# Later gathers for the first keys, and the last three output chunks by halves

## The chip, the cores and the metric

The kernel runs on the 8 cores of one Trainium2 chip. Each core takes 4 of the 32 sequences and works alone; nothing is exchanged between cores. The time is device microseconds from the start of a launch to its end on the slowest core.

## The reference

Four stages are added to a residual stream `x` of shape (32, 32, 512): 32 sequences of 32 tokens. The fourth is attention over a paged cache and sets nearly all of the time.

```python
x = x + L0(x, A, B, itok_B_3_7)          # low rank, 8 adapters
x = x + L1(x, weight, itok_B_0_15)       # one of 16 512x512 matrices per sequence
x = x + L2(x, W, lora_A, lora_B, ...)    # 512x512 and a low-rank term
x = x + L3(x, ...)

# L3: D = 128, HQ = 32, HK = 8, 16 pages of 32 keys per sequence
q = rope(rmsnorm((x @ Wq.T).reshape(b, s, HQ, D), q_norm_w), pos)
k = rope(rmsnorm((x @ Wk.T).reshape(b, s, HK, D), k_norm_w), pos)
v = (x @ Wv.T).reshape(b, s, HK, D)
k_all = concat([k_cache[block_table], k]);  v_all = concat([v_cache[block_table], v])
scores = where(valid, q @ k_all.T * D ** -0.5, -1e30)
o = softmax(scores) @ v_all              # 4 query heads share a key head
return o.reshape(b, s, HQ * D) @ Wo.T    # Wo: (512, 4096)
```

All inputs and outputs are float32.

## The kernel before

A core holds its 128 tokens (4 sequences of 32). The engines' programs are written out by hand: a block for each engine, in the order of its queue, with semaphores between them.

*Projections.* The weights of the fourth stage come in blocks of 512 outputs, 1 MB each, numbered `m`: 0 and 1 are `Wk`, 2 and 3 `Wv`, 4 to 11 `Wq`, 12 to 19 `Wo`. SP issues their loads in this order. Blocks 0 to 3 and 8 to 19 go through a ring of four places (`w_in`), blocks 4 to 7 into `w_more`, which lies where the second sequence's caches come later. TensorE (PE) multiplies a block by the tokens in `project(m)`; VectorE (DVE), ScalarE (ACT) and GpSimd (POOL) normalise and rotate; PE transposes the result (`turn_qk`).

*Caches.* Keys and values of a sequence are gathered from memory by indirect DMAs in POOL's queue. The keys of sequence 0 come in two gathers of half the size (`k_pairs`, L369 to L372); before each, POOL waits until one weight block has landed (`block_ready(m)`). PE waits for both (`k_in[0]`, L926) in `turn_k(0)`, which stands between the projections of blocks 9 and 10. Behind the two gathers POOL's queue has the copies of the new keys (`place_new_keys`) and half of the rotation's additions (`add_halves`).

*Attention.* For each of the 32 pairs of a sequence and a key head, `turn_k`, `scores`, `turn_p` and `values` run on PE, staggered. Scores and output projection use a product of split numbers: a float32 operand is cut into a high and a low part (`..._hi`, `..._lo`), and three matmuls add high by high, high by low and low by high. The queries are kept as `qo_hi` and `qo_lo`, of shape [128, 8, 128, 4]: key head, token, and the 4 query heads that share it. A matmul's stationary operand in `scores` is `unit(q, s)`: 32 tokens by 4 heads of one key head, 128 numbers side by side. The attention's output takes the queries' place.

*Output projection.* 32 chunks `c`, one for each query head; `add_output(c)` (L990) does three matmuls of 512 columns into the one bank `SUM_BANK`, which already holds the residual. Its stationary operand is `o[:, q, :, h]`: 128 tokens of one head of the four, so every fourth number. The weights of `Wo` are split in the same way: the high part by ACT (`split_high`) or POOL, the low part (`split_w_low`, L263) by DVE or, for the last chunk of every eight, by POOL; `w_low_ready(pe, c)` waits for it.

*End.* When all 32 chunks are added, ACT copies `SUM_BANK` in two halves of 256 columns to `out_sb` (L564 to L567), and SP stores each half as soon as it is copied (L318 to L322).

In the profile most matmuls and weight loads carry L823, the helper `mm`; every matmul has a weight load (LDWEIGHTS, engine PEld) of its own.

Of the kernel before, what the change touches and what calls it, by code (L numbers as in the profile page):

```python
# [15 lines left out]
ALU = mybir.AluOpType  # L16
# [4 lines left out]
B_ALL, S, DM = 32, 32, 512  # L21
B = B_ALL // NCORES
T = B * S
KC = DM // P
HD = 128
HALF = HD // 2
HQ, HK = 32, 8
# [7 lines left out]
KB, VB, QB, OB = 2, 2, 8, 8  # L35
# [42 lines left out]
def build(nc, a, out):  # L78
    with ExitStack() as ctx:
# [3 lines left out]
        def sem(name):  # L83
            return ctx.enter_context(nc.semaphore(name))
# [25 lines left out]
        qo_hi, qo_lo = sb("qo_hi", [HK, T, REP], F32R), sb("qo_lo", [HK, T, REP], F32R)  # L110
        k_hi, k_lo = sb("k_hi", [2, KEYS], F32R), sb("k_lo", [2, KEYS], F32R)
        out_sb = r_out[:, 0]
# [4 lines left out]
        def place(name, shape, dt=F32):  # L117
# [34 lines left out]
        w_hi = place("w_hi", [2, BW], F32R)  # L152
# [3 lines left out]
        w_lo = place("w_lo", [2, BW], F32R)  # L156
# [8 lines left out]
        ps = ctx.enter_context(nc.psum_tensor("ps", [P, 8, 512], F32))  # L165

        L0_LOW, L0_OUT, L1_OUT, L1_TURN, L2_LOW, L2_OUT = 0, 1, 2, (3, 4), 5, (6, 7)
        PT_A, PT_B, O_BANK, SUM_BANK = 4, 5, 6, 7

        KT_BANK = [2] * 4 + [(3, 2)[s % 2] for s in range(4, UNITS)]  # L170
        PROJ = [m % 4 for m in range(NPRO - 4)] + [O_BANK, SUM_BANK, O_BANK, 3]
        TURN = [(PT_A, PT_B)[n % 2] for n in range(KB + QB - 2)] + [SUM_BANK] * 2


# [34 lines left out]
            sem("pt_copied"), sem("pv_done"), sem("o_hi_done"), sem("o_lo_done"))  # L209
        w_hi_pool, w_hi_done, w_lo_pool, w_lo_dve, y_done, y_copied = (  # L210
            sem("w_hi_pool"), sem("w_hi_done"), sem("w_lo_pool"), sem("w_lo_dve"), sem("y_done"), sem("y_copied"))

        block = ctx.enter_context(nc.Block())

# [3 lines left out]
        def chunk(c):  # L218
            return slice(512 * c, 512 * (c + 1))

        def seq(b):
            return slice(S * b, S * (b + 1))
# [102 lines left out]
        @block.gpsimd  # L325
        def _(pool):
            def gather(dst, table, rows, done):
                pool.indirect_dma_start(dst, None, table, bass.IndirectOffsetOnAxis(rows, 0)).then_inc(done, 16)  # L328

            nc.gpsimd.iota(positions[:], pattern=[[1, VCH], [VCH, P]], base=0, channel_multiplier=0).then_inc(numbered, 1)  # L330
            pool.wait_ge(idx_ready, 1)

            for h, (kcs, table) in enumerate(((slice(0, KC - 1), "l1_w"), (slice(KC - 1, KC), "l1_w_last"))):
                for b in range(B):
                    gather(w_exp[:, b, kcs].rearrange("p k n -> p (k n)"), a[table], e_idx[:, b:b + 1], exp_in[h])
            nc.gpsimd.memset(v_buf[0][:, VCH], 0.0).then_inc(v_padded, 1)
            pool.wait_ge(idx_ready, 2)

            def gather_keys(b):
                gather(k_buf[b][:].rearrange("p c n -> p (c n)"), a["k_rows"], kv_idx[:, b:b + 1], k_in[b])  # L340

            def gather_values(b):
                gather(v_buf[b % 2][:, 0:VCH].rearrange("p c n -> p (c n)"), a["v_rows"], kv_idx[:, b:b + 1], v_in[b])

            def split_high_ahead(c):

                q, part = c // KC, c % KC
                if c == 0:

                    pool.wait_ge(kt_done, HK)  # L350
                if part == 0:
                    pool.wait_ge(*block_ready(NPRO + q))
                nc.gpsimd.tensor_copy(w_hi[:, q % 2, chunk(part)], w_in[:, (NPRO + q) % WRING, chunk(part)]).then_inc(w_hi_pool, 1)

            def place_new_keys(s):

                b, k = s // HK, s % HK
                if s >= 2:

                    pool.wait_ge(s_done, s - 1)  # L360
                nc.gpsimd.tensor_copy(k_hi[:, s % 2, L:KEYS], kn_hi[:, k, seq(b)])
                nc.gpsimd.tensor_copy(k_lo[:, s % 2, L:KEYS], kn_lo[:, k, seq(b)]).then_inc(kn_placed, 1)


            pool.wait_ge(l1_done, 1)
            nc.gpsimd.memset(v_buf[1][:, VCH], 0.0).then_inc(v_padded, 1)

            pool.wait_ge(idx_ready, 3)
            for h, m in enumerate((KB + VB, KB + VB + 2)):  # L369

                pool.wait_ge(*block_ready(m))
                gather(k_buf[0][:, 2 * h:2 * h + 2].rearrange("p c n -> p (c n)"), a["k_pairs"], k0_idx[:, h:h + 1], k_in[0])  # L372
            pool.wait_ge(kn_lo_done, KB)
            place_new_keys(0)
            place_new_keys(1)
            for n in range(4, KB + QB):
                pool.wait_ge(roped, n + 1)
                add_halves(nc.gpsimd, n)
                if n == 6:
                    gather_values(0)  # L380
                elif n == 7:

                    pool.wait_ge(proj_done, 2 * WRING)
                    gather_keys(1)
                elif n == 8:
                    place_new_keys(2)
                    place_new_keys(3)
            place_new_keys(4)
            gather_values(1)
            for s in range(5, UNITS):  # L390
                if HK + 5 <= s < HK + 5 + AHEAD:

                    pool.wait_ge(p_normed, s - 3)
                    split_high_ahead(s - HK - 5)
                elif s >= SPLIT_FROM:
                    if s == SPLIT_FROM:

                        pool.wait_ge(kt_done, SPLIT_FROM)
                    pool.wait_ge(p_normed, s - 3)
                    split_w_low(pool, nc.gpsimd, s - SPLIT_FROM, w_lo_pool)  # L400
                place_new_keys(s)
                if s == 6:
                    pool.wait_ge(rn_done, KB + QB)
                    gather_keys(2)
                elif s == HK + 4:

                    pool.wait_ge(pv_done, HK)
                    gather_values(2)
                elif s == 2 * HK - 1:

                    pool.wait_ge(kt_done, 2 * HK)
                    gather_keys(3)
                elif s == 2 * HK + 4:
                    pool.wait_ge(pv_done, 2 * HK)
                    gather_values(3)
            for c in range(AHEAD, OB * KC):
                if on_pool[c]:
                    split_w_low(pool, nc.gpsimd, c, w_lo_pool)

        @block.scalar  # L420
        def _(act):
# [11 lines left out]
            for r in range(1, P // R2):  # L433
                ins = nc.scalar.copy(w2b[R2 * r:R2 * (r + 1)], w2b[0:R2])
            ins.then_inc(w2b_copied, 1)
            act.wait_ge(l1_done, 1)
            for h in range(2):
                cols = slice(DM // 2 * h, DM // 2 * (h + 1))
# [3 lines left out]
            def square(n):  # L442
# [6 lines left out]
                for h in range(REP):  # L449
                    if n or h:  # L450

                        act.wait_ge(sq_done, REP * n + h)
                    nc.scalar.activation(sq_out[:], ps[:, PROJ[m], tile(h)], ACT.Square,  # L453
                                         accum_out=stat[:, n % 2, SQ, h:h + 1]).then_inc(sq_done, 1)
# [106 lines left out]
            for c in range(AHEAD, OB * KC):  # L561
                split_high(c)

            act.wait_ge(y_done, OB)  # L564
            for h in range(2):
                cols = slice(DM // 2 * h, DM // 2 * (h + 1))
                nc.scalar.copy(out_sb[:, cols], ps[:, SUM_BANK, cols]).then_inc(y_copied, 1)  # L567

        @block.vector
        def _(dve):  # L570
# [245 lines left out]
            for c in range(OB * KC):  # L816
                if not on_pool[c]:
                    split_w_low(dve, nc.vector, c, w_lo_dve)

        @block.tensor  # L820
        def _(pe):
            def mm(o, lhsT, rhs, start, stop):
                return nc.tensor.matmul(o, lhsT, rhs, start=start, stop=stop)  # L823
# [11 lines left out]
            for kc in range(KC):  # L835
                ins = mm(ps[:, L0_LOW, 0:T], w0b[:, kc], x_t[:, kc], kc == 0, kc == KC - 1)
# [3 lines left out]
            for oc in range(KC):  # L840
                ins = mm(ps[:, L0_OUT, tile(oc)], w0a[:, tile(oc)], low[:], True, True)
# [4 lines left out]
            for kc in range(KC):  # L846
# [4 lines left out]
                for b in range(B):  # L851
                    ins = mm(ps[seq(b), L1_OUT], x_t[:, kc, seq(b)], w_exp[:, b, kc], kc == 0, kc == KC - 1)
            ins.then_inc(l1_done, 1)
            for h in range(2):
                pe.wait_ge(l1_copied, h + 1)
                for n in range(2):
                    ins = nc.tensor.transpose(ps[:, L1_TURN[h], tile(n)], l1_tok[:, tile(2 * h + n)], ident)  # L857
# [8 lines left out]
            for kc in range(KC):  # L866
                ins = mm(ps[R2 * kc:R2 * (kc + 1), L2_LOW, T:2 * T], w2a[:, kc, P:N2 * R2], x_t[:, kc], True, True)
            ins.then_inc(l2_low_done, 1)
            pe.wait_ge(w2_in, 16)
            for h in range(2):  # L870
# [6 lines left out]
                for n in range(2):  # L877
                    ins = mm(ps[:, L2_OUT[h], tile(n)], w2b[:, tile(2 * h + n)], low[:], False, n == 1)
# [111 lines left out]
            def add_output(c):  # L990

                q, h = c // KC, c % KC
                if h == 0:
                    pe.wait_ge(o_lo_done, HK * (B - 1) + q + 1)
                w_low_ready(pe, c)
                for n, (o, w) in enumerate(((qo_hi, w_hi), (qo_hi, w_lo), (qo_lo, w_hi))):
                    ins = mm(ps[:, SUM_BANK], o[:, q, :, h], w[:, q % 2, chunk(h)], False, c == HQ - 1 and n == 2)
                if h == KC - 1:
                    ins.then_inc(y_done, 1)

            turn_k(0)
            project(NPRO - 2, amid=lambda: turn_qk(6))
# [28 lines left out]
            values(UNITS - 2)  # L1031
            add_output(2)
            values(UNITS - 1)
            for c in range(3, HQ):
                add_output(c)


# [64 lines left out]
```

## Time and profile before

| | |
|---|---|
| time, median of 3 runs | 203.48 us (203.27 to 203.59) |
| profiled execution, its own time | 204.38 us |
| its span on the slowest core, core 7 | 202.6 us |
| spans of the 8 cores | 199.3 to 202.6 us |
| PE busy | 181.7 us (90%), 1156 matmuls |
| weight loads (PEld) | 149.9 us (74%), 1156 |
| DVE, ACT, POOL busy | 125.6, 115.3, 59.6 us |
| DMA | 45.41 MB, mean 224 GB/s |

The span runs from the first to the last instruction of a core; the time has some more around it. The profile names its engines PE, PEld, DVE, ACT, POOL and SP; with a q behind it, it is an engine's sequencer or a DMA issued there. "Idle before" is the time that an engine stood still ahead of an instruction, with what ended it behind the arrow. Matmuls are pipelined, and their ends are modelled: starts are safer than durations.

### The profile page before, as it was taken

To read this page: it belongs to the slowest core of one execution; us is meant where nothing else is said; L and a number is where in the kernel's file an instruction comes from. 1 tells how busy PE (TensorE), PEld (TensorE's weight loads), DVE (VectorE), ACT (ScalarE), POOL (GpSimd) and SP (SyncE) were. 2 spreads that over 40 slices of the span, in tenths; PEclk is the share of its full clock that TensorE was granted. 3 is DMA by queue.
4 is the path that set the end of the run, shared out by engine and by line. 5 is a ranking of instruction groups with operands and counts; after the bars stand their busy time and mean duration, and the time that the engine had idled before them with its cause. 6 is when DMAs were issued, how large, how long until landed. Compare 5 with 4: busy or idle time off the path is not lost.

```text
span 202.6 us, 3468 instructions; the slowest of 8 cores (199.3 to 202.6 us)
## 1 busy us (share of the span) xinstructions
PE 181.7 (90%) x1156; PEld 149.9 (74%) x1156; DVE 125.6 (62%) x342; ACT 115.3 (57%) x307; POOL 59.6 (29%) x119
## 2 busy tenths in 40 slices
PE   4430989999997999999999999999999999999993
PEld 3420248444442556699999999999999999999993
DVE  1061024191499689999886787877877786247770
ACT  2006010352456477788876777777778776548761
POOL 4760010001122244470401524440366440002220
PEclk9999999999999999999999999999999999999999
DMA  3999899999999947978698895517324934006501
GB/s 75 298 314 309 255 281 311 335 340 346 303 315 327 349 117 256 265 309 294 218 291 281 264 336 188 236 26 265 152 97 136 353 70 183 3 0 205 209 0 52
DMA packets 6768, 45.41 MB, mean 224 GB/s; under 512 B 960, under 2 KB 1472, under 8 KB 2912
## 3 DMA queue, kind: packets, MB, share of 16 engines
q1 hardware_dynamic: 4416, 24.13, 36.6%
q0 software_dynamic: 2192, 20.97, 30.7%
q8 instruction: 9, 0.15, 0.3%
q10 hardware_dynamic: 144, 0.10, 0.2%
q14 instruction: 7, 0.06, 0.1%
HBM read 44.41 MB, written 0.26 MB: 221 GB/s over the span
## 4 chain that ended last, share of the span: by engine, by line
PE 72%; DMA 21%; issue 2%; POOL 1%; DVE 1%; ACT 1%; ACTq 0%; DVEq 0%
PE ps L823 56%; DMA w_in<-in_l_w 14%; PE ps L966 8%; PE ps L938 7%; DMA w_exp<-in_l_w,e_idx 7%; POOL w_exp L328 1%; PE ps L919 1%; DMA ids<-in_ids 1%; DVE sm L721 1%; ACT pr L495 0%; ACT k_hi L486 0%; PE ps L857 0%; DVE x_t L618 0%; ACT l_tok L439 0%; ACT r_out L567 0%
## 5 line engine op out<-in xcount | busy, mean ns | idle before, releaser
L823 PE MATMUL ps<-pt,v_buf 128*128 128x128 f32 x320 | 41.0, 275 | 0.0
L823 PEld LDWEIGHTS ps<-pt,v_buf 128*128 128x128 f32 x320 | 38.2, 192 | 0.2 <-issue 0.2
L757 DVE TENSOR_TENSOR k_lo<-ps,k_hi 128x512 fp32r<-128x512 f32 x32 | 22.1, 690 | 16.5 <-ACT k_hi L486 16.5
L823 PE MATMUL ps<-w_in,x_t 128*128 128x512 f32 x64 | 29.1, 594 | 1.4 <-DMA w_in<-in_l_w 1.4
L504 ACT COPY pt<-ps 128x640 f32<-128x640 f32 x32 | 22.2, 692 | 9.5 <-PE ps L966 9.5
L263 POOL TENSOR_TENSOR w_lo<-w_in,w_hi 128x512 fp32r<-128x512 f32 x11 | 14.5, 1320 | 38.7 <-ACT w_hi L521 27.8
L495 ACT ACTIVATE pr<-sm,sm_min 128x544 f32<-128x544 f32 x32 | 24.1, 753 | 0.1
L453 ACT ACTIVATE sq_out<-ps 128x128 f32<-128x128 f32 x40 | 11.1, 278 | 22.8 <-PE ps L823 21.8
L721 DVE CUSTOM_DVE_ANT_0 sm<-ps,mask 128x544 f32<-128x544 f32 x32 | 22.9, 716 | 1.0 <-issue 0.5
L966 PE MATMUL ps<-consts_sb,pr 128*128 128x128 f32 x160 | 22.7, 272 | 0.0
L823 PE MATMUL ps<-k_hi,qo_hi 128*128 128x288 f32 x64 | 21.7, 339 | 0.8 <-DVE sm_min L721 0.7
L823 PEld LDWEIGHTS ps<-w_in,x_t 128*128 128x128 f32 x64 | 11.5, 190 | 13.3 <-issue 11.0
L938 PE MATMUL ps<-consts_sb,k_buf 128*128 128x128 f32 x128 | 19.1, 273 | 0.0
L486 ACT CAST k_hi<-ps 128x512 fp32r<-128x512 f32 x32 | 18.4, 574 | 0.9 <-PE ps L938 0.7
L823 PE MATMUL ps<-k_lo,qo_hi 128*128 128x288 f32 x64 | 18.5, 289 | 0.0
L966 PEld LDWEIGHTS ps<-consts_sb,pr 128*128 128x128 f32 x160 | 18.3, 140 | 0.2
L823 PE MATMUL ps<-k_hi,qo_lo 128*128 128x288 f32 x64 | 18.4, 287 | 0.0
L510 ACT CAST qo_hi<-ps 128x128 fp32r<-128x128 f32 x32 | 8.5, 266 | 14.6 <-PE ps L823 14.6
L733 DVE TENSOR_SCALAR pr<-pr,row_inv 128x544 f32<-128x544 f32 x32 | 16.1, 503 | 1.1
L938 PEld LDWEIGHTS ps<-consts_sb,k_buf 128*128 128x128 f32 x128 | 15.0, 141 | 1.2 <-DVE k_lo L757 0.6
L263 DVE TENSOR_TENSOR w_lo<-w_in,w_hi 128x512 fp32r<-128x512 f32 x21 | 13.3, 693 | 3.6 <-ACT w_hi L521 3.6
L521 ACT CAST w_hi<-w_in 128x512 fp32r<-128x512 f32 x24 | 13.1, 618 | 3.8 <-PE ps L823 3.8
(102 smaller groups left out, 319.6 us busy)
## 6 DMA issues: line engine op xcount, KB each, us to landing
w_in<-in_l_w SPq DMA_DIRECT2D x16, 1024.0 KB, 11.3
w_more<-in_l_w SPq DMA_DIRECT2D x4, 1024.0 KB, 22.6
w<-in_l_w SPq DMA_DIRECT2D x1, 1024.0 KB, 8.4
v_buf<-v_tok SPq DMA_DIRECT2D x4, 128.0 KB, 15.3
w2a<-in_l_a SPq DMA_DIRECT2D x1, 320.0 KB, 6.7
x_t<-in_x_t SPq DMA_DIRECT2D x1, 256.0 KB, 2.8
w0b<-in_l_b SPq DMA_DIRECT2D x1, 256.0 KB, 5.4
w0a<-in_l_a SPq DMA_DIRECT2D x1, 256.0 KB, 5.8
```

The lines of the kernel that those rows point to most:

```text
L263: ops.tensor_tensor(w_lo[:, q % 2, chunk(part)], w_in[:, (NPRO + q) % WRING, chunk(part)], w_hi[:, q % 2, chunk(part)].bitcast(F32), ALU.s ...
L453: nc.scalar.activation(sq_out[:], ps[:, PROJ[m], tile(h)], ACT.Square, accum_out=stat[:, n % 2, SQ, h:h + 1]).then_inc(sq_done, 1)
L486: nc.scalar.copy(k_hi[:, s % 2, 0:L], ps[:, KT_BANK[s]]).then_inc(k_hi_done, 1)
L495: nc.scalar.activation(pr[:, s % 2, 0:KEYS], sm[:, s % 2], ACT.Exp, bias=sm_min[:, s % 2:s % 2 + 1], scale=-1.0, accum_out=row_sum[:, s % ...
L504: nc.scalar.copy(pt[:, s % 2], ps[:, PT_A:PT_B + 1].rearrange("p b n -> p (b n)")[:, 0:KPAD]).then_inc(pt_copied, 1)
L521: nc.scalar.copy(w_hi[:, q % 2, chunk(part)], w_in[:, m % WRING, chunk(part)]).then_inc(w_hi_done, 1)
L721: nc.vector.tensor_tensor_reduce(out=sm[:, p], in0=ps[:, 0:2].rearrange("p b n -> p (b n)")[:, SC:SC + KEYS], in1=mask[:, b % 2], scale=-S ...
L733: nc.vector.tensor_scalar(pr[:, p, 0:KEYS], pr[:, p, 0:KEYS], row_inv[:, p:p + 1], None, ALU.mult).then_inc(p_normed, 1)
L757: nc.vector.tensor_tensor(k_lo[:, s % 2, 0:L], ps[:, KT_BANK[s]], k_hi[:, s % 2, 0:L].bitcast(F32), ALU.subtract).then_inc(k_lo_done, 1)
L823: return nc.tensor.matmul(o, lhsT, rhs, start=start, stop=stop)
L938: ins = nc.tensor.transpose(ps[:, KT_BANK[s], tile(c)], k_buf[b][:, c, tile(k)], ident)
L966: ins = nc.tensor.transpose(o, pr[:, s % 2, tile(c)], ident)
```

## The change

Two edits that don't depend on one another. In POOL's queue the two key gathers of sequence 0 wait for weight blocks 6 and 7, in place of 4 and 6. In the output projection the last three chunks (29 to 31) are done in two rounds of 256 columns: first the left half of all three, into `SUM_BANK` as before, then the right half, which starts afresh in bank 0 (`END_BANK`). ACT copies the left half after the first round; DVE copies the right half of `SUM_BANK` meanwhile and adds bank 0 to it after the second round. The two stores by SP stay.

```diff
+        END_BANK, ENDS = 0, 3
...
+        y_half, y_end = sem("y_half"), sem("y_end")
...
             pool.wait_ge(idx_ready, 3)
-            for h, m in enumerate((KB + VB, KB + VB + 2)):
+            for h, m in enumerate((6, 7)):
 
                 pool.wait_ge(*block_ready(m))
                 gather(k_buf[0][:, 2 * h:2 * h + 2].rearrange("p c n -> p (c n)"), a["k_pairs"], k0_idx[:, h:h + 1], k_in[0])
...
-            act.wait_ge(y_done, OB)
-            for h in range(2):
-                cols = slice(DM // 2 * h, DM // 2 * (h + 1))
-                nc.scalar.copy(out_sb[:, cols], ps[:, SUM_BANK, cols]).then_inc(y_copied, 1)
+            act.wait_ge(y_half, 1)
+            nc.scalar.copy(out_sb[:, 0:DM // 2], ps[:, SUM_BANK, 0:DM // 2]).then_inc(y_copied, 1)
...
+            end = slice(DM // 2, DM)
+            dve.wait_ge(y_copied, 1)
+            nc.vector.tensor_copy(out_sb[:, end], ps[:, SUM_BANK, end]).then_inc(y_end, 1)
+            dve.wait_ge(y_half, 2)
+            dve.wait_ge(y_end, 1)
+            nc.vector.tensor_tensor(out_sb[:, end], out_sb[:, end], ps[:, END_BANK, end], ALU.add).then_inc(y_copied, 1)
...
-                for n, (o, w) in enumerate(((qo_hi, w_hi), (qo_hi, w_lo), (qo_lo, w_hi))):
-                    ins = mm(ps[:, SUM_BANK], o[:, q, :, h], w[:, q % 2, chunk(h)], False, c == HQ - 1 and n == 2)
+                for o, w in ((qo_hi, w_hi), (qo_hi, w_lo), (qo_lo, w_hi)):
+                    ins = mm(ps[:, SUM_BANK], o[:, q, :, h], w[:, q % 2, chunk(h)], False, False)
...
+            def add_last_outputs():
+
+                q = OB - 1
+                for half, bank in enumerate((SUM_BANK, END_BANK)):
+                    for c in range(HQ - ENDS, HQ):
+                        if half == 0:
+                            w_low_ready(pe, c)
+                        h = c % KC
+                        cols = slice(512 * h + DM // 2 * half, 512 * h + DM // 2 * (half + 1))
+                        for n, (o, w) in enumerate(((qo_hi, w_hi), (qo_hi, w_lo), (qo_lo, w_hi))):
+                            ins = mm(ps[:, bank, DM // 2 * half:DM // 2 * (half + 1)], o[:, q, :, h], w[:, q % 2, cols],
+                                     half == 1 and c == HQ - ENDS and n == 0, c == HQ - 1 and n == 2)
+                    ins.then_inc(y_half, 1)
...
-            for c in range(3, HQ):
+            for c in range(3, HQ - ENDS):
                 add_output(c)
+            add_last_outputs()
```

## Rows read from the trace of the kernel before

**Rows 1.** Spans of the cores, with their mean granted TensorE clock.
```profile
core 0: 201.8 us, clock 1.000
...
core 7: 202.6 us, clock 1.000
```

**Rows 2.** The span of core 7 in 40 slices, busy share in tenths.
```profile
PE   4430989999997999999999999999999999999993
...
DMA  3999899999999947978698895517324934006501
```

**Rows 3.** Chain of waits, core 7: start, us, what.
```profile
37.88 27.86 DMA w_in<-in_l_w
```

**Rows 4.** Timeline of PE, core 7, projections: start, us, instruction, idle before.
```profile
65.78 1.98 PE L823 MATMUL ps<-w_in,x_t 128*128 128x512 f32 x4 [1.44 <-DMA w_in<-in_l_w]
...
73.63 0.60 PE L938 MATMUL ps<-consts_sb,k_buf 128*128 128x128 f32 x4
```

**Rows 5.** Timeline of PE, core 0, the same stretch.
```profile
64.66 1.88 PE L823 MATMUL ps<-w_in,x_t 128*128 128x512 f32 x4
66.81 0.66 PE L919 MATMUL ps<-consts_sb,r_out 128*128 128x128 f32 x4 [0.27 <-DVE r_out L699]
```

**Rows 6.** Timeline of core 7, its end: PE, ACT, SP.
```profile
197.23 0.39 PE L823 MATMUL ps<-w_hi,qo_hi 128*128 128x512 f32 x1
...
199.11 0.39 PE L823 MATMUL ps<-w_hi,qo_lo 128*128 128x512 f32 x1
199.53 0.65 ACT L567 COPY r_out<-ps 128x256 f32<-128x256 f32 x2 [3.39 <-PE ps L823]
...
200.34 0.42 SPq L321 DMA_DIRECT2D out<-r_out  x1
```

**Rows 7.** Timeline of POOL, core 7, around the two key gathers.
```profile
46.47 0.96 POOL L328 DMA_INDIRECT k_buf<-in_k_pairs,k_idx  x1 [18.70 <-DMA w_more<-in_l_w]
51.77 0.95 POOL L328 DMA_INDIRECT k_buf<-in_k_pairs,k_idx  x1 [4.35 <-DMA w_more<-in_l_w]
59.74 0.40 POOL L361 CAST k_hi<-kn_hi 128x32 fp32r<-128x32 f32 x1 [7.02 <-DVE kn_lo L751]
```

**Rows 8.** Core 7: block 7's issue, its us to landing, the second gather's.
```profile
28.58 0.69 SPq L310 DMA_DIRECT2D w_more<-in_l_w  x1
...
w_more<-in_l_w SPq DMA_DIRECT2D x1, 1024.0 KB, 30.5
...
k_buf<-in_k_pairs,k_idx POOLq DMA_INDIRECT x1, 14.2
```

**Rows 9.** A stretch of core 7; last but one is the DMA share.
```profile
70.00:74.00 4.00, 4.00 (x16) 2.04 (x15) 3.11 (x8) 2.69 (x12) 1.00 (x2) 1.00 0.72 192
```

**Rows 10.** Groups of weight loads by form, core 7: busy us, mean ns, idle before.
```profile
L823 PEld LDWEIGHTS ps<-k_hi,qo_hi 128*128 128x128 f32 x64 | 12.1, 189 | 1.8 <-issue 1.6 <-DVE k_lo L757 0.2
...
L823 PEld LDWEIGHTS ps<-w_hi,qo_hi 128*128 128x128 f32 x32 | 9.9, 310 | 0.0
```

**Rows 11.** Timeline of the weight loads, core 7: scores, then output projection.
```profile
169.14 0.19 PEld L823 LDWEIGHTS ps<-k_hi,qo_hi 128*128 128x128 f32 x1 [0.33 <-issue]
169.25 0.19 PEld L823 LDWEIGHTS ps<-k_lo,qo_hi 128*128 128x128 f32 x1
...
171.55 0.31 PEld L823 LDWEIGHTS ps<-w_hi,qo_hi 128*128 128x128 f32 x1
171.77 0.34 PEld L823 LDWEIGHTS ps<-w_lo,qo_hi 128*128 128x128 f32 x1
```

**Rows 12.** Timeline of PE, core 7: matmuls of 256 columns in the scores.
```profile
169.76 0.28 PE L823 MATMUL ps<-k_lo,qo_hi 128*128 128x256 f32 x1
169.88 0.28 PE L823 MATMUL ps<-k_hi,qo_lo 128*128 128x256 f32 x1
```

**Rows 13.** Group of DVE additions with an operand in PSUM, core 7.
```profile
L618 DVE TENSOR_TENSOR x_t<-x_t,ps 128x256 f32<-128x256 f32 x4 | 1.6, 419 | 13.8 <-PE ps L857 11.5 <-PE ps L823 2.3
```

**Rows 14.** Timeline of POOL, core 7: the low part of the last chunk.
```profile
196.22 1.43 POOL L263 TENSOR_TENSOR w_lo<-w_in,w_hi 128x512 fp32r<-128x512 f32 x1 [4.20 <-ACT w_hi L521]
```

## The prediction

> **What bounds the kernel now.** I read the spans of the cores first. The time is that of the slowest core; core 7 needs 202.6 us, 0.8 us more than core 0, the next one, at an equal granted clock [rows 1]. The slices say that TensorE (PE) is busy almost without a break from the fifth slice on, and that the DMA engines are full, or nearly, from the second to the fourteenth [rows 2]. So two places are left where something other than matrix work can set the end: transfers that arrive late in the first third, and what lies behind the last matmul.
>
> The chain of waits of core 7 shows the first: for 27.86 us it hangs on one load of a weight block, issued at 37.88, landed at 65.74 [rows 3]. That is projection block 8, and in the timeline PE stands idle for 1.44 us ahead of its first matmul [rows 4]. Core 0 doesn't have this wait; its PE goes straight into block 8 and then waits 0.27 us for the rotated queries of VectorE (DVE), ahead of a transposition [rows 5]. A core rid of the 1.44 us would meet the same 0.27, so about 1.2 us of core 7 can be won at most, and 0.8 us of the slowest core's span, as core 0 comes next.
>
> The second is the end. The output projection runs without a gap to its last matmul, which starts at 199.11; ScalarE (ACT) copies two halves from 199.53 on, 0.65 us together, and the second store is issued at 200.34: 1.23 us behind the last matmul's start [rows 6].
>
> **Part 1, the gathers.** The two gathers of sequence 0's keys stand in the queue of GpSimd (POOL) and are let go by blocks 4 and 6, at 46.47 and 51.77 [rows 7]; now blocks 6 and 7 shall let them go. Blocks 5 and 6 landed within those 5.3 us, 2.65 us each. Block 7 landed at 28.58 + 30.5 = 59.1, so it needed 7.3 us, and block 8 then 6.6 us: the gathers shared the engines with them [rows 3, 7, 8]. With the first gather issued at about 51.8, and some microseconds to go before its bytes flow, block 7 has the engines to itself and lands some 3 us behind block 6, at 54.8. Block 8, at the shared pace of 6.6 us, then lands at 61.4. PE wants it at 64.34 (65.78 less 1.44). So the wait on core 7 goes.
>
> What is late next are the keys. From the first gather's issue to the second one's landing it took 51.77 + 14.2 - 46.47 = 19.5 us [rows 7, 8]; from 51.8 on this gives 71.3. PE transposes the first keys at 73.63 [rows 4], without its wait at 72.4, so 1.1 us remain. Blocks 9 to 11 lose what block 8 gains, but the bytes are the same and the engines are down to 0.72 of full from 70 us on [rows 9]; I cost that at nothing, and without this cover a block would be late by up to the 2.65 us that one takes. POOL's own part is the two issues of 0.96 and 0.95 us. Behind the second one it idles 7.02 us until DVE has made the low part of the new keys [rows 7]; an issue 3 us later stays inside that, and even one at 59.1 would push the copies behind it by 0.3 us only.
>
> Worth of part 1: between nothing (the slowest core of a run has no such wait, as core 0 here) and 0.8 us. The median of the runs shown, 203.48, tells which end is nearer. The profiled execution took 204.38 for its span of 202.6, so 1.78 lie outside the span; the median less 1.78 is 201.7, which is core 0's span, not core 7's. So in the timed runs the slowest core probably waits little for block 8. I take 0.2.
>
> **Part 2, the last three chunks by halves.** Nine matmuls of 512 columns become eighteen of 256. The columns are the same, but each matmul has a weight load of its own in the profile, so there are nine more loads, and here lies the cost. A load of 128x128 shows 189 ns in the scores but 310 in the output projection [rows 10]. The operand differs: the scores read the four heads of a group side by side, the output reads one head out of four, every fourth element. How fast such loads follow one another the timeline of the loads tells. In the scores the second begins 0.11 behind the first; in the output projection 0.22 behind it [rows 11]. The 512-column matmuls hide that, as they start 0.235 apart (197.23 to 199.11 in eight steps) [rows 6]. Those of 256 columns can't: in the scores, with the quick loads, they start 0.12 apart [rows 12], so here the load of 0.22 sets the pace.
>
> One step is bounded, then, by 0.12 (the load is hidden after all) and 0.235 (no quicker than now). I take 0.22, since the row with the same operand shows it. From the first start of chunk 29 to the last start of all it is 1.88 us now; afterwards 17 steps of 0.22 are 3.74, so 1.86 more (with the bounds 2.04 and 4.00, so 0.16 and 2.12 more).
>
> By the Trainium skill (TensorE: Matmul & The Clock Gate, section "LDWEIGHTS (loading the stationary operand)") a load's time goes by its columns alone, some 107 ns for 128 of them. The scores' 0.11 agrees with that rule and the output projection's 0.22 doesn't; by the rule the 1.86 would be 0.16. Against the change speaks the Trainium skill on reads that go to another 16-byte line each time, which pay a penalty (SBUF — State Buffer, section "Door 1: The DMA port swizzle (why `[64,N]` ≈ `[32,N]`)"). Every fourth float is such a read, and by this rule the sum goes with the 0.22.
>
> What is won behind the last matmul: the left half's copy and store, and DVE's copy of the old right half, now run under the right half's nine matmuls, 2.0 us against 0.33 for the one copy and about 0.42 for the other; bare, DVE's copy would cost its 0.42. Nothing else is queued behind the new waits of ACT and DVE, and SP has only the two stores. After the last matmul DVE's addition stays. A 256-column matmul shows 0.28 us against 0.39 for 512, DVE or ACT begins 0.03 later (I allow up to 0.13), and an addition of 128x256 with one operand in PSUM took 0.42 [rows 6, 12, 13]. With 0.03 to SP's issue that makes 0.76 to 0.86 from the last start to the second store, in place of 1.23: 0.37 to 0.47 won, and I take 0.42. The store itself stays as it is. Chunk 31's low part comes from POOL at 196.22 + 1.43 = 197.65 [rows 14]; that chunk now begins six steps behind 197.23, at 198.55, or at 197.95 with quick steps, so PE doesn't wait for it.
>
> Part 2 in sum: 1.86 - 0.42 = 1.44 us longer, on every core. Against the profiled execution, core 0 comes to 203.2 and core 7 to 202.6 - 1.2 + 1.44 = 202.8, so 205.0 with the 1.78 outside. Against the median: 203.48 + 1.44 - 0.2 = **204.7**.
>
> **Rivals.**
> A, my forecast (chance 0.70): the strided loads pace the halves. With steps of 0.22 to 0.235 (1.39 to 1.75 longer) and part 1 worth 0.8 to 0, its own range is 204.1 to 205.2.
> B, the other side (0.10): the loads hide behind 256 columns, as in the scores. Part 2 then gives 0.16 - 0.47 = -0.31, with part 1 203.0. Part 2 by itself turns from loss to gain below a step of 0.135 (17 x 0.135 = 1.88 + 0.42). For it speaks that a recorded load is longer than the time it holds up the next (189 against 110 ns); against it, that 310 less the same 79 is 231, and that 0.22 was seen. The Trainium skill's rule on load times, cited above, would give this time.
> C (0.10): the keys come too late. If block 7 still needed until 59.1, the gather behind it would land at 59.1 + 14.2 = 73.3, 0.9 behind 72.4, and PE would wait: 205.6 if that is the core that sets the end. Against it: block 7 was slow because of the gather that no longer runs beside it. It decides once the second landing passes the end of the matmuls ahead of the first key transposition.
> D (0.10): the slowest core of the timed runs does wait for block 8, and the 0.9 us between median and profiled execution are the profiler's. Part 1 then gives 0.8 and the time is 204.1; with the cheapest steps and the full 1.2 us it is 203.7, no change.
>
> **How the numbers follow.** A difference under 0.2% (0.4 us) can't be told from none for this kernel. A, C and most of D are slower by more than that: 0.83. B is faster by 0.5: 0.10. The cheap end of D is no change: 0.07. The range leaves out B and the far ends of C and D: 203.6 to 205.5.
>
> **What would show it.** Right: in the last stage eighteen 128x256 matmuls start about 0.22 apart, each with a weight load of some 0.31, and cover 3.7 us instead of 1.9; DVE's addition follows the last, and the second store is issued 0.8 behind that matmul's start; the key gathers are issued at about 51.8 and 54.8 and landed by 71; no core waits for block 8. Wrong: steps near 0.12 and an earlier end (B); PE idle ahead of the first key transposition (C); a time near 204.1, with no other change in the trace than these (D).

## The result, and the profile after

The changed kernel takes 204.94 us (median of 4 runs, 204.62 to 205.15) against 203.45 (203.27 to 203.59) for the kernel before on the same chip. The ratio is 1.0061, its 95% interval 1.0041 to 1.0082: 1.24 us slower (0.83 to 1.67); the medians lie 1.49 apart, inside that interval. The forecast was 204.7, between 203.6 and 205.5. Ratios, intervals and mean spans below leave out three executions in which the cores of one die were granted a clock of 0.83 to 0.89 and the time came to over 229 us.

The profiled execution took 204.94 us. The spans of its cores, with the mean granted clock:

```profile
core 0: 202.9 us, clock 1.000
...
core 2: 203.1 us, clock 1.000
...
core 7: 202.2 us, clock 0.998
```

Core 7 is 0.4 us shorter than in [rows 1] and no longer the last. Core 0 is 1.1 us longer and, with core 2, sets the end. The slices of core 2, busy share in tenths, have the pattern of [rows 2]: matrix work almost without a break.

```profile
PE   3430989999999999999999999999999999999994
...
DMA  6999799999999929989598777319153832007401
```

**The end.** The timeline of core 2, the last matmuls and what follows them (start, us, instruction, idle before):

```profile
195.89 0.40 PE L830 MATMUL ps<-w_hi,qo_lo 128*128 128x512 f32 x1
196.13 0.28 PE L830 MATMUL ps<-w_hi,qo_hi 128*128 128x256 f32 x1
196.24 0.40 PE L830 MATMUL ps<-w_lo,qo_hi 128*128 128x256 f32 x1
196.34 0.33 PEld L830 LDWEIGHTS ps<-w_hi,qo_lo 128*128 128x128 f32 x1
196.48 0.40 PE L830 MATMUL ps<-w_hi,qo_lo 128*128 128x256 f32 x1
196.58 0.33 PEld L830 LDWEIGHTS ps<-w_hi,qo_hi 128*128 128x128 f32 x1
...
198.31 0.37 ACT L567 COPY r_out<-ps 128x256 f32<-128x256 f32 x1 [3.27 <-PE ps L830]
198.72 0.42 DVE L822 COPY r_out<-ps 128x256 f32<-128x256 f32 x1 [3.31 <-ACT r_out L567]
...
199.98 0.40 PE L830 MATMUL ps<-w_hi,qo_lo 128*128 128x256 f32 x1
200.41 0.42 DVE L825 TENSOR_TENSOR r_out<-r_out,ps 128x256 f32<-128x256 f32 x1 [1.27 <-PE ps L830]
200.86 0.34 SPq L323 DMA_DIRECT2D out<-r_out  x1
```

The first of the eighteen halves starts at 196.13, the last at 199.98: 17 steps in 3.85 us, where nine whole matmuls spanned 1.88 [rows 6]. The first step is 0.11, since its weight load had run under the last 512-column matmul. The sixteen others are 0.234 each, and so are the weight loads behind one another (196.34, 196.58). The half has half the columns and no shorter step. ACT and DVE have copied their halves by 199.14, long before the last matmul. From its start to the second store it is 0.88 us in place of 1.23. From the first start to the second store: 200.86 - 196.13 = 4.73 against 200.34 - 197.23 = 3.11 [rows 6], 1.62 more. Taken on to the end of the span, the same stretch is 6.86 us on the mean of the eight cores against 5.37 before, 1.49 more: from its issue to the end of the span the second store takes 2.13 us in place of 2.26.

The groups of weight loads by form, core 2, repeat [rows 10] (busy us, mean ns, idle before): 189 ns where the four heads lie side by side, 312 where one out of four is read.

```profile
L830 PEld LDWEIGHTS ps<-k_hi,qo_hi 128*128 128x128 f32 x64 | 12.1, 189 | 1.8 <-issue 1.6 <-DVE k_lo L757 0.2
...
L830 PEld LDWEIGHTS ps<-w_hi,qo_hi 128*128 128x128 f32 x35 | 10.9, 312 | 0.0
```

**The gathers.** POOL's queue on core 7, against [rows 7]:

```profile
51.77 0.96 POOL L330 DMA_INDIRECT k_buf<-in_k_pairs,k_idx  x1 [24.80 <-DMA w_more<-in_l_w]
54.09 0.95 POOL L330 DMA_INDIRECT k_buf<-in_k_pairs,k_idx  x1 [1.36 <-DMA w_more<-in_l_w]
59.00 0.40 POOL L363 CAST k_hi<-kn_hi 128x32 fp32r<-128x32 f32 x1 [3.96 <-DVE kn_lo L751]
```

and PE on the same core, against [rows 4, 5]:

```profile
63.45 1.88 PE L830 MATMUL ps<-w_in,x_t 128*128 128x512 f32 x4
65.59 0.66 PE L926 MATMUL ps<-consts_sb,r_out 128*128 128x128 f32 x4 [0.27 <-DVE r_out L699]
...
71.68 0.60 PE L945 MATMUL ps<-consts_sb,k_buf 128*128 128x128 f32 x4
```

Block 7 lands 2.3 us behind block 6. Block 8, issued at 37.09, lands 20.0 us later, at 57.1. The copies of the new keys still wait for DVE, PE goes into block 8 without a wait, and the 0.27 us for the rotated queries that core 0 had before now stands on core 7. No core's PE waits for block 8. The keys are closer than that looks. On core 0 the first gather is issued at 52.18, the second needs 17.5 us from its issue at 54.68 and lands at 72.2. Its POOL, its landing and its PE:

```profile
52.18 0.96 POOL L330 DMA_INDIRECT k_buf<-in_k_pairs,k_idx  x1 [24.38 <-DMA w_more<-in_l_w]
54.68 0.95 POOL L330 DMA_INDIRECT k_buf<-in_k_pairs,k_idx  x1 [1.54 <-DMA w_more<-in_l_w]
...
k_buf<-in_k_pairs,k_idx POOLq DMA_INDIRECT x1, 17.5
...
72.45 0.60 PE L945 MATMUL ps<-consts_sb,k_buf 128*128 128x128 f32 x4
```

The first key transposition starts 0.27 us behind the landing. On core 5 the second gather is issued at 53.52 and needs 17.7 us, to 71.2:

```profile
69.39 1.88 PE L830 MATMUL ps<-w_in,x_t 128*128 128x512 f32 x4
71.29 0.66 PE L945 MATMUL ps<-consts_sb,k_buf 128*128 128x128 f32 x4
```

From the four projection matmuls to the first key transposition it is 1.90 us here and 1.72 on cores 0 and 7 (70.73 to 72.45, 69.96 to 71.68). So the keys hold PE up by 0.18 us on core 5, whose span of 201.8 us ends 1.3 ahead of core 2's.

### The profile page after: what moved, and what is told of

Same layout as the page of the kernel before. It is cut to its first block, busy times and chain, and to the rows that moved or that the text cites. A ratio compares the mean times of both kernels' runs of the same rounds, so it can differ in the third digit from the quotient of the medians.

```text
span 203.1 us, 3488 instructions; the slowest of 8 cores (201.3 to 203.1 us)
## 1 busy us (share of the span) xinstructions
PE 184.1 (91%) x1165; PEld 152.0 (75%) x1165; DVE 127.3 (63%) x344; ACT 115.0 (57%) x306; POOL 59.7 (29%) x119
## 4 chain that ended last, share of the span: by engine, by line
PE 64%; DVE 3%; issue 1%; ACT 0%; DVEq 0%; ACTq 0%
PE ps L830 48%; PE ps L973 8%; PE ps L945 7%; PE ps L926 1%; DVE sm L721 1%; DVE r_out L699 1%; DVE qo_lo L745 1%; DVE stat L680 0%; DVE r_cos L669 0%; ACT k_hi L488 0%; ACT pr L497 0%; DVE r_out L825 0%; DVE stat L677 0%; DVE stat L685 0%; DVE r_sin L669 0%
```

## The experiments

The theory: part 2 costs what the strided weight loads cost, and part 1 is worth nothing that can be measured, because the slowest core of a timed run did not wait for block 8. Its rivals: the sum comes about otherwise (the gathers cost something and the halves less; or part 1 gains its 0.8 and part 2 costs over 2), or the halves are slow for another reason than the stride (the second bank, the split of a chunk, the copies).

Every ratio below is against the kernel before on the same chip.

### Each part alone

The gathers alone, in the kernel before:

```diff
-            for h, m in enumerate((KB + VB, KB + VB + 2)):
+            for h, m in enumerate((6, 7)):
```

> The kernel before with the gathers behind blocks 6 and 7 and nothing else. My theory: no core waits for block 8 any more, but the slowest core of a timed run rarely did, so the time is 0 to 0.8 us shorter, likeliest 0.2 (203.3). Rival (block 8 sits on the slowest core of every run): 0.8 to 1.2 us shorter, 202.3 to 202.7. Rival (keys late): PE idle ahead of the first key transposition, time equal or longer.

Measured: 202.95 against 202.98 us, ratio 0.9995 (0.9985 to 1.0005). In us that is a gain of 0.1, between a gain of 0.3 and a loss of 0.1. The mean of the eight cores' spans is 0.11 longer (from 0.01 shorter to 0.23 longer). Its trace has no wait for block 8 on any core, so the gathers do what they were to do, and the time doesn't follow. This excludes the 0.8 of rival D for these runs. There may have been little to win in them: the kernel before was not traced beside them, and the next kernel, with the same early gathers, shows a single wait of 0.28 us. That a wait like the 1.44 of [rows 4] did not set the end in the runs of the result either rests on their median. Of every timed execution in these experiments 1.76 to 1.89 us lie outside the slowest span, so the 1.78 that the prediction took off is close to a constant, and the slowest span in the timed runs there must have been near 201.7.

The halves alone, with the gathers back behind blocks 4 and 6 in the changed kernel:

```diff
-            for h, m in enumerate((6, 7)):
+            for h, m in enumerate((KB + VB, KB + VB + 2)):
```

> The kernel before with the last three chunks by halves, and the gathers where they were. My theory: eighteen steps of 0.23 and an end 0.4 us shorter, so 1.4 to 1.8 us longer than before: 204.9 to 205.3. Rival (the loads hide and the loss of the change comes from the gathers): 0.3 us shorter than before, 203.1.

Measured: 204.44 against 202.98, ratio 1.0076 (1.0061 to 1.0090), 1.54 us slower (1.24 to 1.83). The whole loss is in the halves, and the trace's 1.62 lies inside the interval. One core, core 7, waits 0.28 us for block 8.

### The same halves with quick loads

The attention's output of the last key head, which chunks 28 to 31 read, is laid down one head after another (`side_hi`, `side_lo`) in place of token by token with the four heads side by side. The matmuls, their number, banks and order stay as they are; only the stationary operand's stride goes from four floats to one. Places that nothing uses any more by then (`x_t`, half of `r_out`) are taken for it, in the changed kernel:

```diff
+        def o_to(high, s):
+            if s % HK < HK - 1:
+                return unit(qo_hi if high else qo_lo, s)
+            return side(high)[:, :, seq(s // HK)].rearrange("p h t -> p t h")
...
+        def o_head(high, q, h):
+            return side(high)[:, h] if q == HK - 1 else (qo_hi if high else qo_lo)[:, q, :, h]
...
-                nc.scalar.copy(unit(qo_hi, s), ps[:, O_BANK, 0:P]).then_inc(o_hi_done, 1)
+                nc.scalar.copy(o_to(True, s), o_from(s)).then_inc(o_hi_done, 1)
...
-                            ins = mm(ps[:, bank, DM // 2 * half:DM // 2 * (half + 1)], o[:, q, :, h], w[:, q % 2, cols],
+                            ins = mm(ps[:, bank, DM // 2 * half:DM // 2 * (half + 1)], o_head(o, q, h), w[:, q % 2, cols],
```

> The changed kernel, but the attention output of the last key head lies one head after another, so the stationary operands of chunks 28 to 31 are 128 numbers side by side. Same matmuls, same number of loads. My theory (the stride of the operand makes the load slow): loads of 0.19, steps of 0.12 over the eighteen matmuls, 2.0 us in place of 3.85, so about 1.8 us shorter than the changed kernel and 0.3 to 0.6 shorter than the kernel before: 202.9 to 203.2. Rival (a 256-column matmul in this stage costs 0.23 whatever its load, for its moving operand or the engines beside it): steps stay at 0.23 and the time at 204.9.

Measured: 202.59 against 202.98, ratio 0.9984 (0.9970 to 0.9999): a little faster than the kernel before, by an interval that just leaves out 1. The mean of the eight cores' spans is clearer: 0.40 us shorter (0.25 to 0.54). The timeline of core 3 at its end:

```profile
195.41 0.28 PE L850 MATMUL ps<-w_hi,side_hi 128*128 128x256 f32 x1
195.53 0.28 PE L850 MATMUL ps<-w_lo,side_hi 128*128 128x256 f32 x1
...
197.44 0.28 PE L850 MATMUL ps<-w_hi,side_lo 128*128 128x256 f32 x1
197.75 0.42 DVE L845 TENSOR_TENSOR r_out<-r_out,ps 128x256 f32<-128x256 f32 x1 [0.25 <-PE ps L850]
198.21 0.34 SPq L343 DMA_DIRECT2D out<-r_out  x1
```

and its weight loads by form, the two operands side by side:

```profile
L850 PEld LDWEIGHTS ps<-w_hi,side_hi 128*128 128x128 f32 x7 | 1.3, 190 | 0.0
...
L850 PEld LDWEIGHTS ps<-w_hi,qo_hi 128*128 128x128 f32 x28 | 8.7, 309 | 0.0
```

The 17 steps take 2.03 us, 0.12 each, and a load is 190 ns where its neighbour with the stride is 309. First start to second store: 2.80 us against 3.11 before, 0.31 less, and the ratio says 0.32 less (0.02 to 0.61). Bank, split and copies were the same as in the changed kernel, so the cause lies in how the operand is stored. It is its stride and not the other place in memory: `qo_hi` itself, read side by side in the scores, loads in 189 ns [rows 10].

Is the gain the halves', or do quick loads help by themselves? Two kernels tell. The side layout in the kernel before, with its 512 columns:

```diff
-                for n, (o, w) in enumerate(((qo_hi, w_hi), (qo_hi, w_lo), (qo_lo, w_hi))):
-                    ins = mm(ps[:, SUM_BANK], o[:, q, :, h], w[:, q % 2, chunk(h)], False, c == HQ - 1 and n == 2)
+                for n, (o, w) in enumerate(((True, w_hi), (True, w_lo), (False, w_hi))):
+                    ins = mm(ps[:, SUM_BANK], o_head(o, q, h), w[:, q % 2, chunk(h)], False, c == HQ - 1 and n == 2)
```

> The kernel before (512 columns to the end, gathers behind blocks 4 and 6), but with the attention output of the last key head laid one head after another, so chunks 28 to 31 have quick loads. My theory: matmuls of 512 columns hide the slow load already, so twelve steps get at most 0.005 to 0.02 us shorter, and the time is that of before within 0.2 us. Rival (the slow load paces the 512-column matmuls too): steps near 0.12 less load time, 0.5 us or more shorter than before.

Measured: 202.94 against 203.11, ratio 0.9994 (0.9982 to 1.0006). Its core 1, first and last matmul of the last four chunks:

```profile
195.39 0.39 PE L843 MATMUL ps<-w_hi,side_hi 128*128 128x512 f32 x1
...
197.91 0.39 PE L843 MATMUL ps<-w_hi,side_lo 128*128 128x512 f32 x1
```

Eleven steps of 0.229 in place of 0.235 [rows 6]: 512 columns need 0.229 by themselves, and the strided load of 0.234 just exceeds them, so it already set the pace in the kernel before. Over four chunks that makes 0.07 us. And the side layout with the halves, the gathers back behind blocks 4 and 6:

```diff
-            for h, m in enumerate((6, 7)):
+            for h, m in enumerate((KB + VB, KB + VB + 2)):
```

> The changed kernel with the quick loads of the side layout and the gathers back behind blocks 4 and 6. My theory (the gathers are worth nothing on the slowest core): the same time as with the later gathers, 0.3 us shorter than before within 0.2 us. Rival (the gathers pay once the end is shorter): up to 0.8 us longer than with the later gathers.

Measured: 202.53 against 203.11, ratio 0.9973 (0.9957 to 0.9989), 0.55 us faster (0.22 to 0.87); the 0.1 to 0.5 that I expected lie mostly inside the interval, the 0.55 just above them. It is the fastest kernel here by its ratio, though its interval overlaps that of the version with the later gathers: a second sign that these are worth nothing that can be measured.

### More loads, fewer loads

Each half of the changed kernel cut once more, 36 matmuls of 128 columns:

```diff
-                            ins = mm(ps[:, bank, DM // 2 * half:DM // 2 * (half + 1)], o[:, q, :, h], w[:, q % 2, cols],
-                                     half == 1 and c == HQ - ENDS and n == 0, c == HQ - 1 and n == 2)
+                            for part in range(2):
+                                at_ = DM // 2 * half + P * part
+                                ins = mm(ps[:, bank, at_:at_ + P], o[:, q, :, h], w[:, q % 2, 512 * h + at_:512 * h + at_ + P],
+                                         half == 1 and c == HQ - ENDS and n == 0 and part == 0, c == HQ - 1 and n == 2 and part == 1)
```

> The changed kernel with each of the eighteen matmuls of 256 columns cut into two of 128, with the strided operand loaded for each: thirty-six matmuls over the same columns. My theory (the strided load paces them, whatever the columns): thirty-six steps of 0.23, so 35 steps of 8.1 us in place of 3.85, some 4.2 us longer than the changed kernel: 208.7 on the scale where before is 203.0. Rival (a fixed time for 256 columns): the steps shrink with the columns, to 0.12 or so, and the time stays that of the changed kernel within 0.5 us.

Measured: 208.39 against 203.11, ratio 1.0264 (1.0243 to 1.0285), 5.36 us slower. The timeline of core 7 has two matmuls to a row:

```profile
195.42 0.46 PE L830 MATMUL ps<-w_hi,qo_hi 128*128 128x128 f32 x2
195.71 0.63 PE L830 MATMUL ps<-w_lo,qo_hi 128*128 128x128 f32 x2
...
203.18 0.67 PE L830 MATMUL ps<-w_hi,qo_lo 128*128 128x128 f32 x2
```

From 195.71 to 203.18 there are 16 pairs of 0.467, so 0.2335 for a matmul with a quarter of the columns. The columns have no part in it: with the strided operand, the count of loads sets the time.

One chunk by halves in place of three:

```diff
-        END_BANK, ENDS = 0, 3
+        END_BANK, ENDS = 0, 1
```

> The changed kernel with the last chunk alone by halves (ENDS = 1): three loads added in place of nine, and nothing else is other. My theory (the cost goes by the loads): six steps in place of three, 0.58 us more, and the copies of the right half no longer hidden, so the end gains 0.2 in place of 0.37: 0.3 to 0.4 us longer than before. Rival (the cost is that of the second bank or of the hand-over to DVE, whatever the number of loads): 1.3 to 1.6 us longer, as in the changed kernel.

Measured: 203.10 against 203.11, ratio 1.0004 (0.9990 to 1.0018), 0.08 us slower (from 0.20 faster to 0.37 slower). A cost of three chunks whatever their number is excluded. The 0.3 to 0.4 I expected reaches beyond the interval's upper end, so the slowest core leaves the size open. The mean of the eight cores' spans, which hangs less on which core comes last, is 0.37 us longer (0.22 to 0.53), as expected. Its trace, core 7:

```profile
196.94 0.28 PE L830 MATMUL ps<-w_hi,qo_hi 128*128 128x256 f32 x1
...
197.99 0.40 PE L830 MATMUL ps<-w_hi,qo_lo 128*128 128x256 f32 x1
198.13 0.42 DVE L822 COPY r_out<-ps 128x256 f32<-128x256 f32 x1 [3.32 <-ACT r_out L567]
198.66 0.42 DVE L825 TENSOR_TENSOR r_out<-r_out,ps 128x256 f32<-128x256 f32 x1
199.10 0.34 SPq L323 DMA_DIRECT2D out<-r_out  x1
```

Five steps take 1.05 us in place of two of 0.235. DVE's copy is no longer covered, it starts behind the last matmul, and the store comes 1.11 us after that matmul's start, hardly better than the 1.23 before. From the first start to the second store 2.16 us; before, the same chunk took 1.23 + 0.47 = 1.70. That is 0.46 more; taken on to the end of the span, on the mean of the eight cores, 4.26 in place of 3.96, 0.30 more.

### The gathers one block later still

Rival C said that the keys can come too late. In the kernel before:

```diff
-            for h, m in enumerate((KB + VB, KB + VB + 2)):
+            for h, m in enumerate((7, 8)):
```

> The kernel before with the gathers behind blocks 7 and 8. In the changed kernel the last gather landed 0.2 to 2.3 us ahead of the first key transposition, and here each gather is let go some 3 us later than there. My theory: the keys come too late, PE stands idle ahead of the first key transposition for 1 to 4 us, and the time is 0.5 to 4 us longer than before. Rival (the keys have room): no idle time there and the time of the kernel with blocks 6 and 7.

Measured: 204.27 against 202.98, ratio 1.0068 (1.0046 to 1.0089), 1.4 us slower (0.9 to 1.8). Five of the eight cores wait ahead of the first key transposition, from 0.32 us (core 2) to 2.18 (core 5, which sets the end):

```profile
73.23 0.66 PE L938 MATMUL ps<-consts_sb,k_buf 128*128 128x128 f32 x4 [2.18 <-DMA k_buf<-in_k_pairs,k_idx]
```

The wait also costs behind itself. In the windows of this core (window, us, then busy us of PE, PEld, DVE, ACT and POOL with their counts, granted clock, DMA share and GB/s) the clock stands near 2.4 GHz before, falls to 0.56 of it behind the idle time, near the level of 1.2 GHz, and comes back:

```profile
66.00:71.00 5.00, 5.00 (x15) 2.10 (x13) 4.42 (x11) 2.66 (x12) 2.14 (x4) 1.00 0.99 327
...
73.70:77.00 3.30, 3.30 (x8) 1.34 (x7) 1.05 (x2) 0.59 (x1) 2.37 (x3) 0.56 0.85 258
77.00:80.00 3.00, 3.00 (x14) 2.04 (x14) 1.45 (x5) 1.06 (x4) 0.00 (x0) 0.92 1.05 306
```

So one block later is enough for C to happen; with blocks 6 and 7, in the trace of the changed kernel, it took 0.18 us of core 5 alone.

### The traces against the times

The stretch runs from the first start of chunk 29 (for one chunk by halves, of chunk 31). To the second store it is read from one core, against 3.11 us before (1.70 for one chunk); to the end of the span it is the mean of the eight cores, against 5.37 (3.96). All are changes in us, with 95% intervals where they are measured.

| kernel | stretch to the second store | stretch to the end of the span | time, measured | mean of the eight spans, measured |
|---|---|---|---|---|
| changed kernel | 4.73 - 3.11 = +1.62 | +1.49 | +1.24 (0.83 to 1.67) | not on record |
| halves alone | | +1.47 | +1.54 (1.24 to 1.83) | +1.38 (1.16 to 1.60) |
| quick loads, halves, later gathers | 2.80 - 3.11 = -0.31 | -0.45 | -0.32 (-0.61 to -0.02) | -0.40 (-0.54 to -0.25) |
| quick loads, halves, old gathers | | -0.42 | -0.55 (-0.87 to -0.22) | -0.51 (-0.65 to -0.36) |
| quarters | 204.34 - 195.42 - 3.11 = +5.81 | +5.67 | +5.36 (4.94 to 5.79) | +5.57 (5.10 to 6.05) |
| one chunk by halves | 2.16 - 1.70 = +0.46 | +0.30 | +0.08 (-0.20 to 0.37) | +0.37 (0.22 to 0.53) |

(The second store of the quarters is issued at 204.34.) The second store's issue misses 0.1 to 0.2 us that the store itself gains. Taken to the end of the span, the stretch accounts for every measured change, of the slowest core and of the mean, within its interval.

## Why the prediction came close, step by step

*The strided loads pace the halves* (rival A): shown. Alone, part 2 costs 1.54 us; with the stride taken out it gains; cut again, it costs in step with the number of loads. The size of one step was off a little: I took 0.22 from one pair of loads [rows 11], it is 0.234, near the upper bound of 0.235, and the 512 columns of before did not quite hide it, as they need only 0.229. A pair of loads seen while others start up is a poorer price than the mean of a run of them. The 17 steps cost 1.97 more, not 1.86.

*What is won at the end*: sized too large, 0.42 for 0.35, and outside the bounds of 0.37 to 0.47. I had taken the 0.28 us of a 256-column matmul from the scores [rows 12], that is, behind quick loads. Behind a strided load the same shape shows 0.40, and DVE starts 0.43 after the matmul's start. With quick loads it starts 0.31 after it and the store comes after 0.77, as worked out. Against that, the store, which I took to stay as it is, came 0.13 shorter, and no run tells why. To the end of the span 0.47 is won on the mean of the eight cores (3.49 from the last matmul's start before, 3.02 after).

*Part 2 in sum*: 1.44 forecast, 1.49 in the traces to the end of the span, 1.54 measured alone. The mechanism held, but that the sums are so close is luck: the steps were 0.11 too cheap and the end 0.07 too generous, and the 0.13 of the store, which stood nowhere in the sum, made up for most of it. It is luck too that the whole change was forecast as 1.24 and the ratio gives 1.24; the medians give 1.49.

*Part 1*: the gathers were issued as forecast (on core 7 at 51.8 and 54.1, on core 0 at 52.2 and 54.7) and no core waited for block 8. The landing of block 8 was sized wrong: on core 7 it came at 57.1, 3 us behind block 7, and not at 61.4: I had priced it at the shared pace of 6.6 us. The worth of 0.2 lies within the measured gain of 0.1 (from a loss of 0.1 to a gain of 0.3). What decided was to set the profiled core 7 against the median: by it, the 1.44 us of waiting [rows 4] were no part of the timed runs' end.

*The keys*: this step failed, as it took core 7's rows for all cores. I had the keys at 71.3 with 1.1 us to spare. On core 7 that was near: 70.8, with 0.9 to spare. On core 0 they landed at 72.2 with 0.27 to spare, since the first gather was issued 0.4 later and the second landed 20.0 us behind that issue in place of 19.5; on core 5 they came 0.18 us too late. It cost the time nothing here, but a chance of 0.10 for C rested on a margin that was not there on every core; the gathers one block later showed the cost of it.

*The rivals.* B, hidden loads, is excluded for this operand by the halves alone; with quick loads it is what happens. The Trainium skill (TensorE: Matmul & The Clock Gate, section "LDWEIGHTS (loading the stationary operand)") prices a load by its columns alone. The runs agree where the 128 numbers lie side by side (steps of 0.12) and not at every fourth (0.234); there the measurement decides. C happened on core 5 alone and did not reach the end. D falls with the gathers alone as far as their runs go; for the runs of the result there are their median and the whole change against it: 0.8 gained would have left 1.49 - 0.8 = 0.69 us of loss, below the interval from 0.83 on.

What stays open: why the second store ends sooner behind its issue, and whether a wait like core 7's set the end of any run of the result: the kernel before was traced once only.

## What to carry to other kernels

Before a matmul is cut into more and narrower ones, compare its columns with the pace of its weight load: here 512 columns (0.229 us) all but covered a strided load (0.234), and every cut was then paid in whole loads. Look at how the stationary operand lies; laid side by side, its load was quick enough for the same cut to gain 0.3 to 0.6 us. And a wait of the slowest core in one profile is worth only what the next core leaves of it, and only if the median of the runs, less the time outside the span, shows that it is there.

## What the runs showed of the hardware

A weight load of 128x128 follows the last after 0.11 to 0.12 us if its operand is contiguous and after 0.234 if it takes every fourth float, and then 128, 256 or 512 columns make no difference to the step (0.2335, 0.234, 0.235). I had not expected that this pace does not depend on the granted clock. In the quarters' windows of core 7 (columns as above) PE is busy without a break, its matmuls of 128 columns each behind a strided load, and the granted clock falls from the level of 2.4 GHz to that of 1.2:

```profile
195.40:198.50 3.10, 3.10 (x15) 3.10 (x15) 0.00 (x0) 0.00 (x0) 0.45 (x1) 1.00 0.02 5
198.50:201.00 2.50, 2.50 (x12) 2.50 (x12) 0.42 (x1) 0.37 (x1) 0.00 (x0) 0.59 0.02 8
201.00:203.50 2.50, 2.50 (x13) 2.50 (x12) 0.00 (x0) 0.00 (x0) 0.00 (x0) 0.50 0.13 45
```

The pairs go on every 0.467 us through all three. Projections in the kernel with the gathers behind blocks 7 and 8 did slow down at the lower clock: four matmuls of 512 columns, 1.88 us elsewhere, show 3.26 there.
